# Two attention layers on one core: the first steps reordered (zero products on TensorE, the order of the loads, who splits the folded weights, the first query in parts)

**Trace summary.** The page is one execution under the profiler, slowest core; times in us unless marked ns, Lnnn a source line. Parts: engine busy times, 40 slices in busy tenths (PEclk is TensorE's granted clock), DMA queues, the critical chain, the costliest instruction groups (busy, mean ns, idle before and its releaser), DMA issues.

```text
span 290.5 us, 4489 instructions
## 1 busy us (share of the span) xinstructions
PE 277.9 (96%) x1568; PEld 235.2 (81%) x1568; DVE 234.1 (81%) x455; ACT 186.3 (64%) x345; POOL 69.1 (24%) x82
## 2 busy tenths in 40 slices
PE   2789999999999999999999999999999999999995
PEld 2667888888888877888788888888888888888895
DVE  0679988889787999978878799988678696878962
ACT  2389876866858667574765665674755665676551
POOL 2744440452417222070201102320000101000000
PEclk9999999999999999999999999999999999999999
DMA  7101122011020020102000010210201111011112
GB/s 190 28 0 34 37 43 57 17 36 38 0 36 3 0 39 5 35 0 36 3 16 20 3 37 3 36 38 2 72 0 38 38 36 39 0 36 39 39 38 71
DMA packets 12390, 8.98 MB, mean 31 GB/s; under 512 B 2448, under 2 KB 11408, under 8 KB 12368
## 3 DMA queue, kind: packets, MB, share of 16 engines
q0 software_dynamic: 1744, 3.97, 7.1%
q1 hardware_dynamic: 10336, 4.59, 5.7%
q10 hardware_dynamic: 288, 0.13, 0.2%
HBM read 6.56 MB, written 2.13 MB: 30 GB/s over the span
## 4 chain that ended last, share of the span: by engine, by line
PE 84%; DVE 8%; ACT 4%; DMA 1%; issue 1%; ACTq 0%; DVEq 0%
PE y L980 28%; PE scores L937 26%; PE pT L955 17%; PE aux L914 4%; DVE nscores L774 3%; PE aux L900 3%; PE aux L895 2%; ACT probs L580 2%; DVE pT_lo L788 1%; DMA w_in<-in_L_conv_wk_dram 1%; PE aux L830 1%; PE scores L980 1%; DVE q_lo L634 1%; DVE dot_sums L706 1%; PE pT L824 1%
## 5 line engine op out<-in xcount | busy, mean ns | idle before, releaser
L774 DVE TENSOR_SCALAR_CACHE_REDUCE nscores<-scores,c_all 128x1024 f32<-128x1024 f32 x64 | 81.9, 1280 | 20.6 <-PE scores L937 20.3
L788 DVE TENSOR_TENSOR pT_lo<-pT,pT_hi 128x512 fp32r<-128x512 f32 x128 | 82.0, 682 | 5.9 <-ACT pT_hi L574 5.8
L574 ACT ACTIVATE pT_hi<-pT 128x512 fp32r<-128x512 f32 x128 | 69.2, 594 | 21.5 <-PE pT L955 20.7
L580 ACT ACTIVATE probs<-nscores,neg_max 128x1024 f32<-128x1024 f32 x64 | 73.9, 1155 | 5.1 <-DVE nscores L774 4.9
L955 PE MATMUL pT<-ident,probs 128*128 128x128 f32 x512 | 66.9, 273 | 1.7 <-DVE pT_lo L788 1.7
L955 PEld LDWEIGHTS pT<-ident,probs 128*128 128x128 f32 x512 | 58.9, 142 | 7.2 <-issue 2.6
L980 PE MATMUL y<-pT_hi,v_hi 128*128 128x512 f32 (+1 forms) x128 | 54.6, 427 | 0.3 <-DVE r_lo L715 0.3
L937 PE MATMUL scores<-r_hi,q_hi 128*128 128x512 f32 x128 | 51.9, 405 | 1.6 <-DVE q_lo L634 1.6
L937 PE MATMUL scores<-r_lo,q_hi 128*128 128x512 f32 x128 | 50.6, 395 | 0.0
L937 PE MATMUL scores<-r_hi,q_lo 128*128 128x512 f32 x128 | 50.5, 395 | 0.0
L980 PE MATMUL y<-pT_lo,v_hi 128*128 128x512 f32 (+1 forms) x128 | 49.7, 388 | 0.0
(11 more groups left out here) (158 smaller groups left out, 291.1 us busy)
## 6 DMA issues: line engine op xcount, KB each, us to landing
inv_all<-inv_rows POOLq DMA_DIRECT2D x15, 256.0 KB, 4.0
x_in<-in_x_dram SPq DMA_DIRECT2D x8, 256.0 KB, 5.2
out_dram<-o_tok SPq DMA_DIRECT2D x7, 256.0 KB, 2.2
out_dram<-o_tok SPq DMA_DIRECT2D x2, 128.0 KB, 1.8
inv_rows<-inv_sum POOLq DMA_DIRECT2D x15, 2.0 KB, 8.4
w_in<-in_L_conv_w_qkv_dram SPq DMA_DIRECT2D x1, 192.0 KB, 3.4
w_in<-in_L_conv_wq_dram ACTq DMA_DIRECT2D x1, 64.0 KB, 2.9
w_in<-in_L_conv_wk_dram ACTq DMA_DIRECT2D x1, 64.0 KB, 4.1
```

Source lines behind the costliest of these rows:

```text
L574: nc.scalar.activation(pT_hi[g % 2][:, PER * half:PER * (half + 1), P * q:P * (q + 1)], pT[half][:], ACT.Copy).then_inc(pT_hi_ready[half], 1)
L580: nc.scalar.activation(probs[n % PBUFS][:], nscores[n % 2][:], ACT.Exp, scale=-1.0, bias=neg_max[:, n:n + 1], accum_out=row_sum[:, n:n + 1 ...
L774: nc.vector.tensor_scalar(nscores[n % 2][:], scores[n % 2][:], c_all[:, n:n + 1], None, ALU.subtract, ALU.min, accum_out=neg_max[:, n:n + ...
L788: nc.vector.tensor_tensor(pT_lo[g % 2][:, rows, cols], pT[half][:], pT_hi[g % 2][:, rows, cols].bitcast(F32), ALU.subtract).then_inc(pT_lo ...
```

**Old kernel.**

| what | value |
|---|---|
| device time, median of 3 runs (lowest, highest) | 293.13 us (291.4, 294.29) |
| time of the profiled execution | 292.32 us |
| its span | 290.5 us |
| PE busy | 277.9 us (96%) |
| DVE busy | 234.1 us (81%) |
| ACT busy | 186.3 us (64%) |
| POOL busy | 69.1 us (24%) |
| chain that ended last | PE 84%, DVE 8%, ACT 4%, DMA 1%, issue 1% |

**Task.**

```python
# layer 0
q, k, v = x @ wq + bq, x @ wk + bk, x @ wv + bv
attn = softmax((q @ k.T) * C ** -0.5)            # 1024 x 1024 for each image
x = (attn @ v) @ wp + bp + x
# layer 1
h = group_norm(x, gamma, beta)                   # 32 groups, eps 1e-3
q, v, k = split(h @ w_qkv + b_qkv, 3)
attn = softmax(scale * (q @ k.T))
out = (attn @ v) @ w_out + b_out + x
```

**Patch.** Seven edits concern the first slots. (1) TensorE makes 7 products of 128x128 zeros, from a tile that VectorE fills, before anything else. (2) wk is loaded on SyncE's queue between the two halves of the first image, and no longer behind wq on ScalarE's; bq and bk are loaded on ScalarE's queue and no longer on GpSimd's. (3) VectorE, and no longer ScalarE, copies the transposed wq and wk out of PSUM and makes the high part of M. (4) The order of the list is transposes of weights, of the first half, M, transposes of the second half, u, query; the query's bias column is made with u. (5) The query ahead of slot 0 is that of tile 0 alone (128 columns); that of tiles 1 to 3 is made behind the scores of slot 0, and that of tiles 4 to 7 in slot 1. (6) The row products of the first half are made for tile 0 first and for tiles 1 to 3 after it; the term is added by a tensor_tensor with a broadcast operand. (7) The scores of slot 0 take the terms with the low part of the query last, and wait for each operand where it is first used.

```diff
@@ -102,7 +103,7 @@
-    for i, use in enumerate([("wT", 0, 0), ("xT", 0, 0), ("M", 0, 0), ("u", 0, 0), ("xT", 0, 1), ("q", 0, 0)]):
+    for i, use in enumerate([("wT", 0, 0), ("xT", 0, 0), ("M", 0, 0), ("xT", 0, 1), ("u", 0, 0), ("q", 0, 0)]):
         put(-1, i, *use)
@@ -116,7 +117,11 @@
         fold_at = at + 4 + last_input
-        put(at, 0, "q", s, 1)
+        if first:
+            put(at, 0, "q", 0, 2)
+            put(at + 1, 1, "q", 0, 1)
+        else:
+            put(at, 0, "q", s, 1)
         if s < B:
@@ -157,15 +162,21 @@
-    both = ("q", "v", "wvp", "M", "Me")
+    both = ("q", "v", "wvp", "Me")
     hi_number = {use: i for i, use in enumerate(aux_at[k] for k in aux_order
...
     bank_of |= {("xT", 0, 0): "pT0", ("xT", 0, 1): "pT1", ("M", 0, 0): "y", ("u", 0, 0): "scores1", ("q", 0, 1): "pT0",
-                ("xT", 1, 1): "y"}
+                ("q", 0, 2): "y", ("xT", 1, 1): "y"}
     in_bank = {name: [aux_at[k] for k in aux_order if bank_of[aux_at[k]] == name] for name in bank_of.values()}
+    def q_cols(s, c):
+        if s == 0 and c != 1:
+            return slice(P, COLS) if c else slice(0, P)
+        return slice(c * COLS, (c + 1) * COLS)
@@ -367,8 +383,10 @@
                         sp.wait_ge(v_lo_ready, (b - 2) * CHUNKS + c + 1)
-                        sp.wait_ge(dots_ready, (b - 2) * CHUNKS + c + 1)
+                        sp.wait_ge(dots_ready, (b - 2) * CHUNKS + c + 2)
                     sp.dma_start(x_in[b % 2][:, rows, :], x_tok[b, :, rows, :]).then_inc(x_ready[b][c], 16)
+                    if b == 0 and c == 0:
+                        sp.dma_start(w_in[0][:, 1, :], wk).then_inc(k_in, 16)
@@ -405,21 +423,20 @@
                                     pattern=[[-1, P]], channel_multiplier=1).then_inc(ident_ready, 1)
-            for i, b in enumerate((bq, bk)):
-                pool.dma_start(b_in[0][:, i:i + 1], column(b)).then_inc(qk_bias_in, 16)
-            def row_products(s, c):
+            def row_products(s, c, a=0, b=PER):
                 if s:
-                    pool.wait_ge(dots_summed, (s - 1) * CHUNKS + c + 1)
+                    pool.wait_ge(dots_summed, (s - 1) * CHUNKS + c + 2)
                 else:
...
                 pool.wait_ge(x_ready[s][c], 16)
-                nc.gpsimd.tensor_tensor(dots[c][:], x_in[s % 2][:, PER * c:PER * (c + 1), :],
-                                        u0[:, None, :P].broadcast_to([P, PER, P]), ALU.mult).then_inc(dots_ready, 1)
-            for c in range(CHUNKS):
-                row_products(0, c)
+                nc.gpsimd.tensor_tensor(dots[c][:, a:b, :], x_in[s % 2][:, PER * c + a:PER * c + b, :],
+                                        u0[:, None, :P].broadcast_to([P, b - a, P]), ALU.mult).then_inc(dots_ready, 1)
+            row_products(0, 0, 0, 1)
+            row_products(0, 0, 1, PER)
+            row_products(0, 1)
             nc.gpsimd.memset(ones[:], 1.0).then_inc(ones_ready, 1)
@@ -492,7 +509,8 @@
             act.dma_start(w_in[0][:, 0, :], wq).then_inc(q_in, 16)
-            act.dma_start(w_in[0][:, 1, :], wk).then_inc(k_in, 16)
+            for i, b in enumerate((bq, bk)):
+                act.dma_start(b_in[0][:, i:i + 1], column(b)).then_inc(qk_bias_in, 16)
             nc.scalar.preload_act_table(ACT.Exp)
@@ -501,8 +519,11 @@
                 tiles, row = bank(use)
-                if kind in ("mean", "var", "bias", "bias2", "z"):
+                if kind in ("mean", "var", "bias", "bias2", "z", "M") or use == ("wT", 0, 0):
                     return
+                if kind == "q":
+                    cols = q_cols(s, c)
+                    row = row[:, :cols.stop - cols.start]
                 act.wait_ge(aux_ready, u + 1)
@@ -529,11 +550,10 @@
                 elif kind == "u":
+                    nc.scalar.activation(fb0[:], row[:, P + 1:P + 2], ACT.Copy, scale=-factor).then_inc(fb_ready, 1)
                     nc.scalar.activation(u0[:], row[:, :P + 1], ACT.Copy, scale=factor).then_inc(freed(use)[0], 1)
...
                     nc.scalar.activation(foldT[:], tiles[:, 0, :], ACT.Copy, scale=-1.0).then_inc(freed(use)[0], 1)
-                elif kind == "M":
-                    nc.scalar.activation(m_hi[0][:], tiles[:, 0, :], ACT.Copy, scale=-factor).then_inc(aux_hi, 1)
                 elif kind == "Me":
@@ -594,6 +614,7 @@
+            nc.vector.memset(warm[:], 0.0).then_inc(warm_ready, 1)
             VAR_STEP = 2
@@ -631,10 +652,17 @@
                     bias = fb[:, j:j + 1] if l else fb0[:]
+                    cols = q_cols(s, c)
+                    row = row[:, :cols.stop - cols.start]
                     nc.vector.scalar_tensor_tensor(q_lo[:, cols], row, bias, q_hi[:, cols].bitcast(F32),
                                                    ALU.add, ALU.subtract).then_inc(freed(use)[0], 1)
+                elif use == ("wT", 0, 0):
+                    dve.wait_ge(aux_ready, u + 1)
+                    nc.vector.tensor_copy(wqkT[0][:], tiles[:, 0:2, :]).then_inc(freed(use)[0], 1)
                 elif kind == "M":
-                    nc.vector.tensor_scalar(fb0[:], row[:, P:P + 1], -factor, None, ALU.mult).then_inc(fb_ready, 1)
+                    dve.wait_ge(aux_ready, u + 1)
+                    nc.vector.tensor_scalar(m_hi[0][:], tiles[:, 0, :], -factor, None, ALU.mult).then_inc(m_hi_ready, 1)
+                    dve.wait_ge(m_hi_ready, 1)
                     nc.vector.scalar_tensor_tensor(m_lo[0][:], tiles[:, 0, :], -factor, m_hi[0][:].bitcast(F32),
@@ -698,14 +726,15 @@
-            def sum_products(s, c):
-                k = s * CHUNKS + c
-                cols = slice(k * PER, (k + 1) * PER)
+            def sum_products(s, c, a=0, b=PER):
+                k = s * CHUNKS + c + (b == PER)
+                first = (s * CHUNKS + c) * PER
+                cols = slice(first + a, first + b)
                 dve.wait_ge(dots_ready, k + 1)
-                nc.vector.tensor_reduce(dot_sums[:, cols], dots[c][:], AX.X, ALU.add).then_inc(dots_summed, 1)
+                nc.vector.tensor_reduce(dot_sums[:, cols], dots[c][:, a:b, :], AX.X, ALU.add).then_inc(dots_summed, 1)
                 dve.wait_ge(dots_summed, k + 1)
-                nc.vector.tensor_scalar(c_all[:, cols], dot_sums[:, cols], u0[:, P:P + 1], None, ALU.add
+                nc.vector.tensor_tensor(c_all[:, cols], dot_sums[:, cols], u0[:, P:P + 1].broadcast_to([P, b - a]), ALU.add
                                         ).then_inc(c_ready, 1)
@@ -752,7 +781,7 @@
                 read_aux(use, u)
-            sum_products(0, 0)
+            sum_products(0, 0, 0, 1)
             for n in range(END):
@@ -800,6 +829,8 @@
                 if n == 0:
+                    sum_products(0, 0, 1, PER)
+                if n == 1:
                     sum_products(0, 1)
@@ -859,14 +890,12 @@
                     pe.wait_ge(*freed(("wT", 0, 0)))
-                    nc.tensor.matmul(tiles[:, 0, :], wqkT[0][:, 0, :], wqkT[0][:, 1, :], start=True, stop=True)
-                    pe.wait_ge(qk_bias_in, 16 * 2)
-                    last = nc.tensor.matmul(tiles[:, 1, 0:1], wqkT[0][:, 1, :], b_in[0][:, WQ[0]:WQ[0] + 1],
-                                            start=True, stop=True)
+                    last = nc.tensor.matmul(tiles[:, 0, :], wqkT[0][:, 0, :], wqkT[0][:, 1, :], start=True, stop=True)
                 elif kind == "u":
...
                     nc.tensor.matmul(tiles[:, 0, :], bk_rows[:], wqkT[0][:, 0, :], start=True, stop=True)
-                    last = nc.tensor.matmul(tiles[:, 1, 0:1], bk_rows[:], b_in[0][:, WQ[0]:WQ[0] + 1],
+                    nc.tensor.matmul(tiles[:, 1, 0:1], bk_rows[:], b_in[0][:, WQ[0]:WQ[0] + 1], start=True, stop=True)
+                    last = nc.tensor.matmul(tiles[:, 1, 1:2], wqkT[0][:, 1, :], b_in[0][:, WQ[0]:WQ[0] + 1],
                                             start=True, stop=True)
@@ -905,7 +934,9 @@
                     i = 1 + j if l else 0
-                    waits = keys_ready(s, c)
+                    cols = q_cols(s, c)
+                    row = row[:, :cols.stop - cols.start]
+                    waits = keys_ready(s, c % 2)
                     pe.wait_ge(*waits[0])
@@ -914,28 +945,42 @@
+            pe.wait_ge(warm_ready, 1)
+            for _ in range(WARM_UP):
+                nc.tensor.matmul(scores[0][:, :P], warm[:], warm[:], start=True, stop=True)
             pe.wait_ge(ident_ready, 1)
...
                     s, i = n // TILES, n % TILES
-                    if i % PER == 0:
+                    if n and i % PER == 0:
                         pe.wait_ge(*freed(("q", s, i // PER)))
...
                         pe.wait_ge(*freed(("u", 0, 0)))
+                        pe.wait_ge(fb_ready, 1)
+                        pe.wait_ge(*freed(("q", 0, 2)))
                     if n >= 2:
...
                     tile = slice(i * P, (i + 1) * P)
-                    terms = ((q_hi, r_hi[s % B]), (q_lo, r_hi[s % B]), (q_hi, r_lo[s % B]))
```

(48 more changed lines are left out.)

**Predicted.** TensorE, 96% busy from about slot 4, was taken to set the pace. The first minimum comes some 4 us earlier, much is given back, and 293.13 less about 1.9 gives 291.2 us, range 289.2 to 293.2.

**Effect.** Faster: a run takes 0.52% less time than it did.

| | before | changed |
|---|---|---|
| median of 20 runs (lowest, highest) | 292.13 us (291.4, 294.29) | 291.0 us (290.65, 296.86) |
| ratio, 95% interval | | 0.9948 (0.9928 to 0.9967) |
| profiled execution, its span | 292.32, 290.5 us | 296.86, 295.0 us |
| another profiled execution, its span | | 291.22, 289.4 us |
| start of minimum 0, 1, 2 | 14.29, 17.01, 18.21 us | 10.28, 13.93, 18.04 us |

What follows compares the result with a forecast made beforehand.

Steps and rivals of the forecast that it cites:

- A shift handed on by a full TensorE: From about slot 4 TensorE sets the pace, so the change is worth whatever earlier start it hands to that steady part.
- Most of the 4 us given back in slots 1 and 2: Slots 1 and 2: waits for later query splits put minimum 1 at 13.6 us, minimum 2 near 18, hardly before its 18.21.
- work that no longer crowds ScalarE: Second transposes of probabilities, held 1.40 us at 22.07, come 1 to 2 us earlier, and the shift lasts to the end.
- The way to a longer kernel: Split query of tiles 4 to 7 holds the transposes some 1.5 us beyond their old place: about 294.6 us.
- The rate of TensorE: Before the first scores: if zero products bring the higher rate forward, about 1.5 us of the products is saved.
- The load of wk, about 1 us earlier: Start-up: wk, landing at 5.34 us, comes about 1 us earlier when put behind half an image, not sharing queues with all.
- The query of one tile and the small row products: Before the first minimum: take out most of the 1.56 us wait for the split query and the 1.33 us addition.

**Why the prediction was right, and where its terms were off.**

**The main cause.** The kernel is 0.5% shorter (ratio 0.9948, 0.9928 to 0.9967) because the second transposes of probabilities start at 20.90 us instead of 22.07, and what follows takes 268.5 us, against 268.4 before. (In the other execution of the changed kernel they start at 20.68 us; it lost time later to a late load.) The zero products are the part without which there is no gain: taken out of the changed kernel they leave 293.9 us, 1.0018 of the time before, with slow products up to 13.8 us (the first four transposes of the image took 1.06 us, 0.60 with the zeros). Added alone to the kernel before they give 0.9967. The earlier loads are needed too: with wk and the biases loaded as before, the changed kernel took 292.2 us (0.9994, 0.996 to 1.0028). How a typical run of that kernel loses its time is open: its one trace, of the longest run, shows products slow up to about 19.5 us in spite of the zeros. The copies moved to VectorE, the order of the list, the row products and the order of the terms in slot 0 were not taken out one by one.

**A shift handed on by a full TensorE.** The prediction said that the change is worth the earlier start of the steady part and nothing else. Right: the second transposes moved from 19.67 to 23.67 us among five kernels (the kernel before, as it is and with the zeros added; the changed one, as it is, without the zeros, and with the query of tiles 4 to 7 a slot earlier), and the ends of their spans moved with them to within 0.1 us. With the loads as before (26.18 us) it was within 0.3 us. What breaks it is a loss behind that point: the granted clock of 0.50 for some 3 us cost 0.8 us with the query in halves, and a late load with such a stretch behind it cost 5.8 us in one execution of the changed kernel.

**Most of the 4 us given back in slots 1 and 2.** The minima were put at 10.2, 13.6 and 18 us and came at 10.28, 13.93 and 18.04. The reason named, that the query of tiles 4 to 7 is split only behind the exponential of slot 1, is shown: with this query made one slot earlier the second transposes started at 19.67 us and the kernel took 289.6 us (0.9911). So is the reason why 1 to 2 us should remain, work that no longer crowds ScalarE: the high part of the first transposes follows their start by 0.66 us and not 2.5, as ScalarE has split the next image by then. The way to a longer kernel, that the split of the last query would hold the first transposes some 1.5 us beyond their old place, did not come: they started at 18.27 us, 18.12 before. That the first minimum came to within 0.1 us was luck: of its 4.0 us the zeros gave 2.6 and all else 1.4, where 1.5 and about 2.6 had been put.

**The rate of TensorE.** The prediction put 1.5 us on the higher rate, for the products before the scores. For these it was right: from the first product of weights to the first scores the changed kernel took 4.10 us, and 5.55 without the zeros. But the term was undersized, as it ended at the scores: without the zeros the products stay slow through those of slot 0, which took 1.3 us more (2.97 us from the first scores to the first minimum, against 1.70). The first minimum came at 12.89 us and not 10.28, and the second transposes 3.0 us later. And it is no fixed amount: the kernel before took 291.08 to 294.37 us over 23 runs, the changed one on the same chip 290.59 to 291.6 over 12. The fastest differ by 0.5 us, the slowest by 2.8. (It was less even in the first measurement: 292.43, 292.64 and 296.86 us among its 20 runs.) The trace of the kernel before shows slow products up to 10.7 us; that its long executions end their slow phase later still was not seen in a trace of it. The Trainium skill, "TensorE: Matmul & The Clock Gate", Part 1, says that the number of matmuls at the lower level differs from run to run of one kernel. The traces here show it among kernels that all began with the same zeros: their products turned fast at about 4.4, 6 to 7, 9.4 and 19.5 us. The two traces of the changed kernel do not differ in this, as both are fast from the first product of weights.

**The load of wk, about 1 us earlier.** Its first product did start at 4.48 us instead of 5.48 (4.81 in the other execution), but in the first execution 0.92 us of that was lost at once: VectorE's list has the rows made of bk ahead of the copy of the transposed weights, bk landed at 5.47 us, and TensorE waited for the copy until 6.24. In the other bk landed at 4.94 us and that wait was under 0.1 us. The prediction did not look at bk.

**The query of one tile and the small row products.** These were to take out most of a 1.56 us wait and of a 1.33 us addition. The query did its part at the first minimum: with the query in two halves and that of tiles 4 to 7 in slot 0, the first minimum was 1.1 us later. At the end that kernel, at 290.48 us, was still not longer than the changed one, but there the last query was early again: with the one-tile query and the last query in slot 0 the second transposes came 0.45 us earlier still. The addition, now of one column, took 0.49 us in one execution and 1.18 in the other, and left as it was, with four columns, it took 0.52 us in the kernel before with the zeros added. So this term was in good part imagined: the addition's time was not that of its columns but that of a GpSimd product beside it.

**The sum.** 291.2 us was forecast and 291.0 measured, but that closeness is luck: the forecast started from a median of 293.13 that 20 runs put at 292.13. The gain of 1.9 us that was forecast is 1.1 us by the medians and 0.52% of 292.13, or 1.5 us, by the ratio. The second transposes, forecast 1 to 2 us earlier, came 1.39 or 1.17 us earlier.

**What to carry to other kernels.**

In a start-up, follow one late event, the one from which the busiest engine never waits again, and not the first milestone: 4 us at the first minimum were 1.2 to 1.4 us there, and making one query a slot earlier gained about as much again (ratio 0.9911 against 0.9948, second transposes 1.0 us earlier). Engines work in program order, so a load that is brought forward helps only if what stands ahead of its user in that engine's list is early as well: here the bias ahead of the copy cost 0.92 us in one execution and next to nothing in another. Where runs of a kernel spread by 3 us, look for a start at the lower rate before counting instructions: work that costs nothing while loads run may narrow the spread (3.3 to 1.0 us on one chip here) more than it betters the best case (0.5 us).

**What the runs showed of the hardware.**

- **The granted clock of the first microseconds.** By stretches the profile reads 1.00 there, while 128x512 products take 0.63 us each at 10.52 us without the zeros and 0.39 later: at the start the level has to be read from durations. In the middle of a run the granted clock does show it: 0.50, the lower of the two levels (1.2 and 2.4 GHz), after a wait of 1.95 us with TensorE idle (the kernel with the query in two halves), and there the same products took 0.63 us too.
- **VectorE beside GpSimd.** An addition of one column took 1.18 us, from 9.18 to 10.36 us; GpSimd's products, begun earlier, ended at 7.68 + 2.66 = 10.34 us. The same operation on four columns ran 0.16 us in the kernel with the query in two halves, at 16.98 us, where GpSimd stood idle. The Trainium skill, "SBUF — State Buffer", section "SBUF: two separate sides", says that a VectorE operation with two SBUF inputs and a GpSimd operation reading SBUF exclude each other for a whole instruction; the trace agrees. Without the zeros the addition of one column fell at 10.48 us, where one GpSimd product ends and the next begins (10.6 us), and took 0.16 us. The one-operand form of the kernel before fared no better, 1.33 us beside a GpSimd product.
